# An attention and spectral-FFN kernel: the fold of the FFN weights moves from VectorE during the first attention steps to GpSimd during the K and Q projections

### What is the reference?

```python
# per batch element: x is [2048, 1024] float32, 16 heads of 64
h = layernorm(x)
q, k, v = rope(h @ Wq.T), rope(h @ Wk.T), h @ Wv.T
att = softmax(q @ k.T / 8)               # per head
x = x + layernorm((att @ v) @ Wo.T)
h2 = layernorm(x)
y = real(ifft(fft(h2) @ (w_real + 1j * w_imag))) + bias
x = x + layernorm(y)
```

### Which lines change?

The eight blocks of W go to two buffers in x's place (`xs`), which is free once the layer norm of x is done; ScalarE's queue issues them during K and Q, block b behind the rope of tile 3b+2. GpSimd instead of VectorE folds them, ahead of its first copies of Q. The table Ct and the edges come on ScalarE's queue before K, into other places; St comes when the last Q tile is projected (its place is Wq's). M starts at step 4 and takes 20 units in 13 steps. The quarters of M's second product get other buffers (one shared `p` instead of two, so each block row waits for GpSimd's rows before it), and the first exp waits for all folds, since block buffer 1 lies where the exp's output goes.

```diff
-    Wm = [xs[:, 0:2048], x1g[:, 0:2048]]
-    tabC, tabS = hr[:, 4096:8192], W0[:, 4096:8192]
+    Wm = [xs[:, 0:2048], xs[:, 2048:4096]]
+    tabC, tabS = early[:, 1536:6144], W0[:, 4096:8192]
-    quarter = lambda nb, k: ((x1g, xs)[nb % 2])[:, 512 * k:512 * k + 512] if k < 4 else \
-        x1g[:, 2048 + 512 * (nb % 2):2560 + 512 * (nb % 2)]
+    q_set = [hr[:, 4096:8192].bitcast(F32), xs[:, 0:2048]]
+    quarter = lambda nb, k: q_set[nb % 2][:, 512 * k:512 * k + 512] if k < 4 else x1g[:, 0:512]
...
-    M_START = 12
+    M_START = 4
-        return max(0, min(FIRST[-1], 5 * (i - M_START + 1) // 3))
+        return max(0, min(FIRST[-1], 20 * (i - M_START + 1) // 13))
...
# SyncE queue
         for g in range(NT):
+            if g == NT - 1:
+                e.wait_ge(t_qp, NT)
+                e.dma_start(out=St, in_=st_h[:]).then_inc(d_st, 16)
             to_rT(NT + g, U0, g)
-        for i in range(NB):
-            e.wait_ge(d_rT[i], 16 * (2 * NT // NB))
-        e.dma_start(out=Wd[0], in_=wd_h[0][:]).then_inc(d_wedge[0], 16)
...
-        e.dma_start(out=Ct, in_=ct_h[:]).then_inc(d_p0t, 16)
-        e.dma_start(out=St, in_=st_h[:]).then_inc(d_p0t, 16)
...
-        for b in range(1, 8):
-            if b == 1:
-                e.wait_ge(v_fold, 4 + 2)
-            else:
-                e.wait_ge(v_fold, 4 + 2 * (b - 1))
-            e.dma_start(out=Wm[b % 2], in_=wm_h[b % 2][:, 2048 * (b // 2):2048 * (b // 2) + 2048]).then_inc(d_wm[b % 2], 16)
# GpSimd, behind the load of Wq; edge_fold and fold as they were on VectorE
+        edge_fold(0)
+        edge_fold(1)
+        for b in range(8):
+            fold(b)
# TensorE, m_part
+                if k == 1:
+                    e.wait_ge(d_st, 16)
                 if k < 16 and k % 4 == 0:
-                    e.wait_ge(v_fold, 4 + 4 * (k // 4 + 1))
+                    e.wait_ge(g_fold, 4 + 4 * (k // 4 + 1))
# VectorE, m_quarters and the attention of the first query group
-            if nb >= 2:
-                e.wait_ge(g_m, 4 * nb - 4)
+            if nb >= 1:
+                e.wait_ge(g_m, 4 * nb)
...
-        edge_fold(0)
-        fold(0)
-        edge_fold(1)
-        fold(1)
...
-                    if h < 3:
-                        fold(2 * h + 2); fold(2 * h + 3)
-                    elif h in (8, 10, 11, 12):
+                    if h in (8, 10, 11, 12):
                         m_quarters((8, 10, 11, 12).index(h))
# ScalarE, behind the V projection
+        e.dma_start(out=Ct, in_=ct_h[:]).then_inc(d_p0t, 16)
...
+        for b in range(8):
+            e.wait_ge(g_fold, 4 if b < 2 else 4 + 2 * (b - 1))
+            e.wait_ge(v_rope, 3 * b + 2)
+            e.dma_start(out=Wm[b % 2], in_=wm_h[b % 2][:, 2048 * (b // 2):2048 * (b // 2) + 2048]).then_inc(d_wm[b % 2], 16)
...
         for i in range(NQG * NH * HS):
             e.wait_ge(t_sc, i + 1)
+            if i == 0:
+                e.wait_ge(g_fold, 20)
```

More of the change, by code:

```diff
@@ L115, in build @@
     d_tab, d_ones = S("d_tab"), S("d_ones")
-    d_p0t, d_wedge = S("d_p0t"), [S("d_wedge0"), S("d_wedge1")]
+    d_p0t, d_st, d_wedge = S("d_p0t"), S("d_st"), [S("d_wedge0"), S("d_wedge1")]
     d_wm = [S("d_wm0"), S("d_wm1")]
@@ L131, in build @@
     t_sc, t_pv, t_op, t_ff = S("t_sc"), S("t_pv"), S("t_op"), S("t_ff")
-    v_half, v_fold, v_pq = S("v_half"), S("v_fold"), S("v_pq")
+    v_pq = S("v_pq")
     v_st, v_mv = S("v_st"), S("v_mv")
@@ L141, in build @@
     a_h2, a_y4 = S("a_h2"), S("a_y4")
+    g_half, g_fold = S("g_half"), S("g_fold")
     g_m, g_const, g_qz = S("g_m"), S("g_const"), S("g_qz")
@@ L149, in build @@
     early = x1g[:].bitcast(BF16)
-    rsc, cosb, sinb = early[:, 0:1024], early[:, 1024:1536], early[:, 1536:2560]
+    cosb, sinb = early[:, 0:512], early[:, 512:1536]
+    rsc = rec[:].bitcast(BF16)
     qz, biasb, onesb = hr[:, 0:2048], hr[0:1, 2048:3072], hr[0:1, 3072:3200]
     h2s, h2T = hr[:, 4096:6144], hr[:, 6144:8192]
-    Wm = [xs[:, 0:2048], x1g[:, 0:2048]]
-    tabC, tabS = hr[:, 4096:8192], W0[:, 4096:8192]
+    Wm = [xs[:, 0:2048], xs[:, 2048:4096]]
+    tabC, tabS = early[:, 1536:6144], W0[:, 4096:8192]
     Ct, Crow = tabC[:, 0:2052], tabC[0:1, 2056:2569]
@@ L162, in build @@
     X_v = [W1[:, 2048 * i:2048 * i + 2048] for i in range(4)]
-    Fd_v = [tabC[:, 3200:3204], tabC[:, 3204:3208]]
-    Fo = [tabS[0:1, 2048:2561], tabS[0:1, 2564:3076]]
-    X_c = {0: tabC[:, 3208:3212], 3: tabC[:, 3212:3216]}
+    Fo = [tabC[0:1, 3096:3609], tabC[0:1, 3612:4124]]
+    Fd_v = [tabC[:, 4128:4132], tabC[:, 4132:4136]]
+    X_c = {0: tabC[:, 4136:4140], 3: tabC[:, 4140:4144]}
     X1e, X2e = tabS[0:1, 3080:3593], tabC[0:1, 2576:3088]
-    Wd = [x1g[:, 2100:2116], x1g[:, 2116:2132]]
-    Wo1 = x1g[0:1, 0:2052]
-    quarter = lambda nb, k: ((x1g, xs)[nb % 2])[:, 512 * k:512 * k + 512] if k < 4 else \
-        x1g[:, 2048 + 512 * (nb % 2):2560 + 512 * (nb % 2)]
+    Wd = [hr[:, 3200:3232].bitcast(F32), hr[:, 3232:3264].bitcast(F32)]
+    Wo1 = xs[0:1, 0:2052]
+    q_set = [hr[:, 4096:8192].bitcast(F32), xs[:, 0:2048]]
+    quarter = lambda nb, k: q_set[nb % 2][:, 512 * k:512 * k + 512] if k < 4 else x1g[:, 0:512]
     edge_q = [quarter(0, 0)[0:1], quarter(0, 1)[0:1]]
@@ L240, in _ @@
             to_rT(g, U1, g)
-            if g == 0:
-                e.wait_ge(a_h, NT)
-                e.dma_start(out=Wm[0], in_=wm_h[0][:, 0:2048]).then_inc(d_wm[0], 16)
         def xload2(n):
@@ L250, in _ @@
         for g in range(NT):
+            if g == NT - 1:
+                e.wait_ge(t_qp, NT)
+                e.dma_start(out=St, in_=st_h[:]).then_inc(d_st, 16)
             to_rT(NT + g, U0, g)
-        for i in range(NB):
-            e.wait_ge(d_rT[i], 16 * (2 * NT // NB))
-        e.dma_start(out=Wd[0], in_=wd_h[0][:]).then_inc(d_wedge[0], 16)
-        e.dma_start(out=Wd[1], in_=wd_h[1][:]).then_inc(d_wedge[0], 16)
-        e.dma_start(out=Wo1, in_=wo1_h[0][:]).then_inc(d_wedge[0], 16)
-        e.dma_start(out=Ct, in_=ct_h[:]).then_inc(d_p0t, 16)
-        e.dma_start(out=St, in_=st_h[:]).then_inc(d_p0t, 16)
-        e.dma_start(out=Crow, in_=crow_h[:]).then_inc(d_p0t, 16)
-        e.wait_ge(v_fold, 3)
-        e.dma_start(out=Wo1, in_=wo1_h[1][:]).then_inc(d_wedge[1], 16)
-        for b in range(1, 8):
-            if b == 1:
-                e.wait_ge(v_fold, 4 + 2)
-            else:
-                e.wait_ge(v_fold, 4 + 2 * (b - 1))
-            e.dma_start(out=Wm[b % 2], in_=wm_h[b % 2][:, 2048 * (b // 2):2048 * (b // 2) + 2048]).then_inc(d_wm[b % 2], 16)
         e.wait_ge(g_m, 16)
@@ L335, in _, with edge_fold, fold @@
                 e.dma_start(out=sinb[:], in_=sinT_h[:]).then_inc(d_tab, 16)
-        e.wait_ge(t_vp, NT)
-        wload(W0[:], wq_h, d_wq)
+        def edge_fold(w):
+            op = (ALU.add, ALU.subtract)[w]
+            e.wait_ge(d_wedge[w], (48, 16)[w])
+            if w == 0:
+                e.tensor_tensor(Wd[0][:, 0:8], Wd[0][:, 0:8], Wd[0][:, 8:16], ALU.add)
+                e.tensor_tensor(Wd[1][:, 0:8], Wd[1][:, 0:8], Wd[1][:, 8:16], ALU.subtract)
+            e.tensor_tensor(Wo1[:, 0:1026], Wo1[:, 0:1026], Wo1[:, 1026:2052], op).then_inc(g_half, 1)
+            e.wait_ge(g_half, w + 1)
+            if w == 0:
+                e.tensor_tensor(Fd_v[0], Wd[0][:, 0:4], Wd[0][:, 4:8], ALU.add).then_inc(g_fold, 1)
+                e.tensor_tensor(Fd_v[1], Wd[1][:, 0:4], Wd[1][:, 4:8], ALU.add).then_inc(g_fold, 1)
+                e.tensor_tensor(Fo[0], Wo1[:, 0:513], Wo1[:, 513:1026], ALU.add).then_inc(g_fold, 1)
+            else:
+                e.tensor_tensor(Fo[1][:, 0:512], Wo1[:, 0:512], Wo1[:, 513:1025], ALU.subtract).then_inc(g_fold, 1)
+        def fold(b):
+            db, w, blk_w = b // 2, b % 2, Wm[b % 2]
+            e.wait_ge(d_wm[w], 16 * (db + 1))
+            e.tensor_tensor(blk_w[:, 0:1024], blk_w[:, 0:1024], blk_w[:, 1024:2048],
+                            (ALU.add, ALU.subtract)[w]).then_inc(g_half, 1)
+            e.wait_ge(g_half, 3 + b)
+            for i, op in (((0, ALU.add), (2, ALU.subtract)), ((1, ALU.add), (3, ALU.subtract)))[w]:
+                e.tensor_tensor(F_v[i].rearrange("p (k d) -> p k d", d=512)[:, :, 128 * db:128 * db + 128],
+                                blk_w[:, 0:512].rearrange("p (k d) -> p k d", d=128),
+                                blk_w[:, 512:1024].rearrange("p (k d) -> p k d", d=128), op).then_inc(g_fold, 1)
         def q_half(hc):
@@ L382, in _ @@
         e.dma_start(out=biasb, in_=bias_h[:]).then_inc(d_bias, 16)
+        e.wait_ge(t_vp, NT)
+        wload(W0[:], wq_h, d_wq)
+        edge_fold(0)
+        edge_fold(1)
+        for b in range(8):
+            fold(b)
         def m_rows(nb):
@@ L507, in m_part @@
                     e.wait_ge(a_m, k - 1)
+                if k == 1:
+                    e.wait_ge(d_st, 16)
                 if k == 0:
-                    e.wait_ge(d_p0t, 48)
+                    e.wait_ge(d_p0t, 32)
                     e.wait_ge(v_rope, 2 * NT)
                 if k < 16 and k % 4 == 0:
```

(20 more changed lines are left out.)

### Where does the old version spend its time?

How to read it: one execution, slowest core, us unless ns; L and a number is a source line. 1 busy time by engine, 2 the same in 40 slices (tenths; PEclk the granted TensorE clock), 3 DMA queues, 4 the chain that set the end, 5 groups by cost and what they waited for, 6 DMA issues and landing times.

```text
span 862.8 us, 12646 instructions; the slowest of 8 cores (857.5 to 862.8 us)
## 1 busy us (share of the span) xinstructions
PE 807.8 (94%) x3737; PEld 345.1 (40%) x3737; DVE 536.9 (62%) x512; ACT 576.8 (67%) x594; POOL 209.2 (24%) x339
## 2 busy tenths in 40 slices
PE   0999999997599999999999999999999999999885
PEld 0454444442244344334443444444444444444331
DVE  3353699885683346456666665766666576566674
ACT  2344000006399699898888988989888898888412
POOL 3242100100000022612222332223422224221343
PEclk9999999999699999999999999999999999999988
DMA  9593954443630000160201020110210011211033
GB/s 204 139 192 72 161 108 80 79 74 88 213 128 1 1 1 2 49 98 11 64 25 38 25 62 25 37 38 25 58 41 25 26 38 41 36 47 38 24 109 111
DMA packets 65093, 56.84 MB, mean 66 GB/s; under 512 B 52227, under 2 KB 54404, under 8 KB 64004
## 3 DMA queue, kind: packets, MB, share of 16 engines
q1 hardware_dynamic: 59478, 47.26, 20.6%
q0 software_dynamic: 5552, 8.78, 7.0%
HBM read 43.85 MB, written 8.39 MB: 61 GB/s over the span
## 4 chain that ended last, share of the span: by engine, by line
PE 90%; DMA 5%; DVE 2%; issue 1%; ACT 1%; POOL 0%; SPq 0%; DVEq 0%; POOLq 0%; ACTq 0%
PE psA L613 27%; PE psB L632 25%; PE psB L544 10%; PE psA L544 8%; PE psB L685 5%; PE psB L657 5%; PE psB L456 4%; DMA W<-wvt 3%; PE psA L685 1%; PE psA L657 1%; PE psB L689 1%; DMA x1g<-wim 1%; PE psB L458 1%; PE psA L561 1%; DVE rec L832 0%
## 5 line engine op out<-in xcount | busy, mean ns | idle before, releaser
L976 ACT ACTIVATE xs<-psA 128x1024 bf16<-128x1024 f32 x512 | 515.9, 1025 | 188.1 <-PE psA L613 176.2
L832 DVE RECIPROCAL rec<-psB 64x512 f32<-64x512 f32 x64 | 214.7, 3355 | 155.2 <-PE psB L632 154.4
L613 PE MATMUL psA<-hr,U 128*128 128x512 bf16 x1024 | 306.3, 381 | 2.0 <-ACT xs L976 1.0
L632 PE MATMUL psB<-xs,U 128*128 128x512 bf16 x1024 | 306.0, 380 | 0.0
L632 PEld LDWEIGHTS psB<-xs,U 128*128 128x128 bf16 x1024 | 100.0, 98 | 122.4 <-issue 3.0
L613 PEld LDWEIGHTS psA<-hr,U 128*128 128x128 bf16 x1024 | 89.7, 97 | 139.7 <-issue 57.1
L544 PE MATMUL psB<-W,U 128*128 128x512 bf16 x432 | 97.6, 382 | 0.7 <-DMA W<-wvt 0.7
L324 POOL TENSOR_SCALAR vv<-mv 128x1 f32<-128x1 f32 x64 | 16.7, 261 | 333.3 <-DVE mv L736 333.0
L347 POOL COPY hr<-U 64x512 bf16<-64x512 bf16 x64 | 39.4, 616 | 215.2 <-PE psA L613 136.0
L544 PE MATMUL psA<-W,U 128*128 128x512 bf16 x336 | 74.8, 379 | 0.0
L657 PE MATMUL psB<-W 128*128 128x512 bf16 x224 | 72.0, 379 | 0.1
(11 more groups left out here) (129 smaller groups left out, 542.2 us busy)
## 6 DMA issues: line engine op xcount, KB each, us to landing
xs<-x SPq DMA_DIRECT2D x32, 512.0 KB, 4.4
out<-x1g SPq DMA_DIRECT2D x15, 512.0 KB, 2.7
xs<-wrm SPq DMA_DIRECT2D x4, 1024.0 KB, 7.8
x1g<-wim SPq DMA_DIRECT2D x4, 1024.0 KB, 6.3
W<-wvt POOLq DMA_DIRECT2D x2, 1024.0 KB, 24.3
W<-wkpt POOLq DMA_DIRECT2D x1, 2048.0 KB, 26.7
W<-wqpt POOLq DMA_DIRECT2D x1, 2048.0 KB, 18.2
W<-wot POOLq DMA_DIRECT2D x1, 2048.0 KB, 17.0
```

The source lines that it names most:

```text
L613: ins = e.matmul(ps[:, 512 * k:512 * k + 512], U1[:, T * (h // 2) + 128 * kt:T * (h // 2) + 128 * kt + 128], qz[:, QG * (hc % NB):QG * (hc ...
L632: ins = e.matmul(pv, U2[:, o:o + 128], PT[:, 1024 * (i % NB) + 512 * k:1024 * (i % NB) + 512 * k + 512], start=(kt == 0), stop=(kt == NT - 1))
L832: e.reciprocal(rec[o:o + 64, :], pv[l:l + 64, :]).then_inc(v_rc, 1)
L976: e.activation(slot(PT, i, NB), pss_of(i), AF.Exp, scale=0.125).then_inc(a_exp, 1)
```

### What were the times without the change?

| what | before |
|---|---|
| median of 3 timed runs (lowest to highest) | 864.82 us (864.8 to 865.49) |
| the profiled execution: its time, its span (slowest of 8 cores) | 864.39 us, 862.8 us |
| spans of the 8 cores | 857.5 to 862.8 us |
| busy share of the span: TensorE, ScalarE, VectorE, GpSimd | 94%, 67%, 62%, 24% |
| TensorE busy and granted clock, 200 to 210 us | 10.00 of 10 us, 1.00 |
| the same, 210 to 220 us | 1.28 of 10 us, 0.67 |
| the same, 220 to 230 us | 5.31 of 10 us, 0.50 |
| the same, 230 to 240 us | 10.00 of 10 us, 0.98 |
| VectorE and GpSimd busy, 110 to 140 us (K and Q projections) | 28.12 and 0.00 of 30 us |
| share of the 16 DMA engines, 80 to 110 us; 110 to 140 us | 0.77; 0.47 |

### What happened to the run time?

The kernel now needs 0.87% less time.

| what | before | after |
|---|---|---|
| median time of the runs | 865.01 us | 857.36 us (856.73 to 858.79) |
| ratio after to before, 95% interval | | 0.9913 (0.9896 to 0.993) |
| profiled execution: time, span of the slowest core | 864.39, 862.8 us | 858.79, 857.1 us |
| spans of the 8 cores: range, mean | 857.5 to 862.8, 859.9 us | 846.1 to 857.1, 851.5 us |

Faster by 7.65 us, where 16 were forecast.

What follows compares the result with a forecast made beforehand. TensorE was taken to bound the kernel nearly everywhere. From 864.8 us, 16.0 off for stall and clock loss, 0.6 off for filling steps 4 to 11, 0.6 added for a short wait: 848.8 us, range 845.5 to 854.0.

Steps and rivals of the forecast that it cites:

- The stall of TensorE at the first unit of M: At M's first unit TensorE waits 13.4 us for VectorE's folds; with folds made before attention, this should go whole.
- filling attention steps 4 to 11: In attention steps 4 to 11, scores and exp alternate without M; filling them gives about 0.6 us more.
- GpSimd folds a block in about 5 us: During K and Q, about 5 us a block as an estimate, eight about 40 us, against some 110 us available.
- a short wait for the table St or a late last rope: A short wait for St or a late last rope: 0.6 us subtracted from the gain.
- The clock loss: After the stall TensorE runs at half clock from 224.7 to about 230.0 us; the 2.6 us lost should go whole.
- VectorE has 0.3 us of each 3.46 us tile idle: In K and Q, rope takes about 3.1 us of each 3.46 us VectorE tile, leaving 0.3 us idle.
- a mild form that costs 2 to 5 us: A mild hold-up of VectorE's sums or the transposes in K and Q, 2 to 5 us, inside the predicted range.
- by over 2 us a tile in 16 tiles: Hold-up of VectorE's sums or transposes in K and Q; attention starts 20 us late, 869 us; slower at all 0.04.
- the transposes are held up by W's transfers: In K and Q, folds and W's transfers delay sums or transposes over 2 us a tile: 869 us; slower 0.04.

### Why was the prediction right in its sign and wrong in its size?

The main cause: GpSimd's folds begin, by the time their loads take to land, just ahead of VectorE's bf16 sums of rope and hold them up by up to 2.0 us each. On the slowest core the 32 sums take 36.4 us instead of 22.2. With each fold released by the end of a sum instead, and all else equal, the kernel takes 847.66 us instead of 857.36; with W's loads left out and the folds released by a sum, it takes 848.3 us, and 861.08 us when about 2 us of small fills move each fold to just ahead of the next sum.

- *The stall of TensorE at the first unit of M goes (13.4 us) with the half clock behind it (2.6 us), and 0.6 us more come from filling attention steps 4 to 11.* Right for a kernel whose rope keeps up: with each fold released behind a sum, stall and half clock are gone on all eight cores, and the kernel is 16.6 us below its runs of before (864.29 to 847.66), as many as were reckoned. That the two agree so closely is in part luck. The 16.0 us were read from the slowest core; on average over the eight cores the stall was 11.8 us and the half clock cost about 2.2 us (an estimate from busy time and granted clock), 14.0 us together, while the mean span fell by 16.8 us. Where the other 2.8 us come from was not tested, nor were the 0.6 us by themselves.
- *GpSimd folds a block in about 5 us, all eight in about 40.* Right: on the slowest core the folds take 19.0 us for the sums of 1024 columns and 22.4 us for those of 512.
- *0.6 us are taken off for a short wait for the table St or a late last rope.* This is the step that failed: the term was mis-sized. No wait for St appears in the list of waits; the late rope is what costs. Over the eight cores TensorE waits 4.6 to 11.7 us for rope, 6.9 on average. The cores then lose about 2.2 us on average at half clock. Less the 0.9 us that TensorE waits for the first exp when the folds are released behind a sum, that is 8.2 us in place of 0.6; the mean span of the eight cores differs by 8.4 us (851.5 against 843.1).
- *The clock loss goes whole.* It moved instead. At the start of attention TensorE of the slowest core waits 2.07 and then 2.34 us for the last ropes; the granted clock falls in the second wait and is 0.50 from 212 to 217 us. With the folds released behind a sum it is 1.00 from 190 to 230 us.
- *VectorE has 0.3 us of each 3.46 us tile idle.* Too much. Where rope runs back to back, one tile follows another in 3.26 us, so a lag shrinks by 0.20 us a tile, 6.4 us over all 32. The sums' 14.2 us could not be worked off.
- *GpSimd's folds hold up VectorE's sums in a mild form that costs 2 to 5 us, or by over 2 us a tile in 16 tiles, 20 us in all.* The mechanism was named rightly, its size was not: the mean loss of 8.2 us lies between the two. No count of meetings stood behind either price. One collision costs up to 2.0 us, and in the example shown the loop from a sum's end over the load's issue and its landing to the fold takes 5.56 us, against 5.82 us from that end to the second sum behind it: the fold is led onto the sum. On two cores six of the eight folds began less than half a us ahead of a sum, on the other six none to three, so the phase differs from core to core.
- *Or the transposes are held up by W's transfers.* Not the main cause. With all loads kept and the folds cut to two columns, one core waited 9.4 us for transposes, and the kernel took 847.35 us.

Core 1 shows the balance in one place. Before, it lost 10.9 us to the stall and ran at half clock behind it; after, 11.7 us to rope and 5 us at half clock. Its span went from 857.5 to 857.1 us: a wait was exchanged for another. Cores whose loads landed at other moments gained (core 7, sums of 28.7 us: from 862.8 to 848.9 us), and the slowest core sets the time.

The Trainium skill, page "SBUF — State Buffer", section "Who interferes with whom", says that a VectorE `tensor_tensor` with both inputs in SBUF contends with a GpSimd instruction that reads SBUF, and the section "SBUF: two separate sides" that whichever starts first keeps the shared pair of ports for its whole instruction. The traces agree: the sum, with both inputs in SBUF, ends 0.54 us behind the end of a 2.35 us fold; the products with one input in PSUM stay at 1.22 us; and with folds in pieces of 256 columns a sum that meets one takes about 0.5 us more instead of 2.0.

### What carries over to other kernels?

Before work is moved to an idle engine, ask which operations of the busy neighbour it can hold up, and when it will begin: here the same GpSimd work cost nothing behind a sum and some 10 us ahead of one. Work released by a DMA that the neighbour's own loop triggers can keep nearly the same phase to that loop, so collisions may repeat rather than average out (here six of eight on two cores, none to three on the others); release it by the event after which the neighbour is safe, or cut it into short instructions. Reckon slack from the length of the operations back to back: an engine with 0.2 us free in 3.46 could not work off a lag of 14 us in 32 tiles.

### What did the runs show of the hardware?

- A bf16 sum of 128x1024 from SBUF, 0.69 us alone, took up to 2.70 us when a GpSimd float32 sum had begun just ahead of it. The other way round GpSimd gave way: a fold that began 0.27 us behind a sum took 2.63 us instead of 2.34.
- TensorE at full clock waited 2.07 us, ran four matmuls and waited 2.34 us: the granted clock fell to 0.50 within the second wait, at about 210.2 us, and stayed there until 217 us, as it fell within the single wait of 13.4 us before. With the folds released behind a sum, a wait of 0.9 us at the same place left it at 1.00.
- Cutting GpSimd's sums of 1024 columns (2.34 us) into four of 256 made them slower in all (3.2 us with a sum of VectorE's between them) and the kernel faster, 847.64 us against 857.36.
